# Three reorderings in a decoder mixer: an earlier residual, values ahead of sums, factors ahead of coefficients

## The chip, the cores and the metric

The kernel runs on one core of a Trainium2 chip. The metric is the device time of one execution in microseconds (us). Three timed runs of the kernel before gave 2966.95 us as their median, from 2965.31 to 2973.88. The execution that the profiler recorded took 2971.86 us.

## The reference, cut to what matters

One decoder layer in float32 over x of shape (4, 1024, 256): a state-space mixer, then cross attention on a short context, then a mixture of experts, each behind a layer norm and with a residual. The change touches the mixer alone. For each batch row, 32 heads, 32 states and 16 channels per head it computes:

```
proj = x_normed @ W_in.T                     # gate, value_raw, (dt, k) per head
value = silu(causal_conv4(value_raw));  u = value per head
bc = value @ W_bc.T -> Bz, Bx, Cz, Cx        # each divided by (its norm over the 32 states + eps)
for t:                                       # a two-row state (z, s) per head, state and channel
    S = 1 / (1 + dt*k + dt*dt*A)
    z = S * (z - dt*A*s + dt * Bz*u)
    s = s + dt*z + dt * Bx*u
    y = sum_n Cz*z + Cx*s
x = x + ((y + skip*value) * silu(gate)) @ W_out.T
```

## The kernel before

The mixer works in chunks. A unit u (of 16) holds 64 steps of all 4 batch rows, 256 tokens. Inside a chunk the recurrence is turned into matrices: a 2x2 transition `phi[t]` is evolved step by step on VectorE, the inputs are pulled back through it and the read-outs pushed forward, and a causal 64x64 product takes the place of the scan. A unit is done in four quarters gp = 0 to 3 of 8 heads each; n = 4*u + gp numbers them, and n0 = 4*u. The text calls them quarter 1 to 4.

Every engine has its own program, its order written out by hand, and waits on semaphores.

- **VectorE**, in unit u: `read_out(u, 0)`, `post(u-1, 3)`, `factors(n0+2)`, `ends(u)` (L1066), `inputs(u, 1)`, `read_out(u, 1)`, `residual(u-1)` (L1156), `inputs(u, 2)`, `mask(u, 0)` (L1122), `read_out(u, 2)` with `factors(n0+3)` (L1061) inside it, `post(u, 0)`, `inputs(u, 3)`, `mask(u, 1)`, `read_out(u, 3)`. Then come the 64 steps of the next unit's `phi` (L1004, L1010), with the later masks and posts woven in, and `inputs(u+1, 0)`. `inputs` begins at L1074 and ends at L1088, `read_out` begins at L1096 and ends at L1113, `post` is L1134, L1140 and L1147.
- **TensorE** does one step for each quarter: it turns the inputs (L706), projects a quarter three ahead of the running one (L679, four tiles, between the other pieces), at gp = 0 multiplies the previous unit's result by W_out (`outputs(u-1)`, L772, into PSUM tile `yp`), then causal products (L719), sums of squares for the norms (`summed`, L694), `mixed_states` (L732 to L742, into the same `yp`), `next_states` (L754), the second `summed` and `mixed_values` (L764). `mixed_states(u, 0)` waits for `x1_ready`, as `yp` holds the result that `residual(u-1)` reads. `mixed_values` waits for the mask.
- **ScalarE** copies and squares the projections, makes the norms (L852 to L858) from the sums, scales the coefficients (`coefs`, L823) and makes the decays.
- **SyncE** issues every DMA of the mixer on one queue, in program order. `store_factors(n)` (L568) writes the factors of quarter n to memory. `load_input_factors(n)` waits until the quarter before has used tile `fb` and until the store has landed, and reads them back spread over the partitions (L573, 4 DMAs of 32 partitions, 128 KB each). `load_output_factors(n)` does so for tile `fc`, as soon as the quarter before has used it. `load_coefs(u+1, i)` (L531) is 4 DMAs of 256 KB, `load_sg` (L555) one of 512 KB.

Which quarter is projected ahead matters: in the step of gp = 0 it is quarter 4 of the same unit, and its sums lead to `factors(n0+3)` inside the same unit; in the other steps it belongs to the next unit.

Of the kernel before, what the change touches and what calls it, by code (L numbers as in the profile page):

```python
# [405 lines left out]
def mixer(nc, d, st, wbc, x, x1, x_out, ahead):  # L406

    with ExitStack() as ctx:
# [115 lines left out]
        def _(sp):  # L524
# [4 lines left out]
            def load_coefs(u, i):  # L529
                for j in range(J):  # L530
                    sp.dma_start(coef[N * j:N * j + N, i], heads(par(u, 3 * i), j)).then_inc(w_in, 16)  # L531
# [16 lines left out]
            def load_valt(u):  # L548
                sp.dma_start(valt[:, u % 2], st["valt"][u]).then_inc(valt_in, 16)

            def load_dub(u):
                sp.dma_start(dub[:], st["vtok"][u].rearrange("q s b m -> (q s) b m")).then_inc(dub_in, 16)
# [13 lines left out]
            def store_factors(n):  # L566
                sp.wait_ge(fac_ready, n + 1)
                sp.dma_start(st["fac"][n].rearrange("r (c t) -> c r t", c=4), nr[:]).then_inc(fac_out, 16)  # L568

            def load_factors(dst, signal, n, c0):  # L570
                src = st["fac"][n].rearrange("(c j i) t -> j c (i t)", c=4, j=J)
                for j in range(J):
                    sp.dma_start(dst[N * j:N * j + N].rearrange("p c i t -> p c (i t)"),  # L573
                                 src[j, c0:c0 + 2].unsqueeze(0).broadcast_to([N, 2, 2 * UT])).then_inc(signal, 16)

            def load_input_factors(n):
                if n > 0:
                    sp.wait_ge(in_ready, n)
                sp.wait_ge(fac_out, 16 * (n + 1))
                load_factors(fb, fb_in, n, 0)  # L580

            def load_output_factors(n):
                if n > 0:
                    sp.wait_ge(out_ready, n)
                load_factors(fc, fc_in, n, 2)
# [31 lines left out]
            for u in range(NU):  # L617
                n0 = GP * u
                more = u + 1 < NU
                load_input_factors(n0 + 1)  # L620
                if u > 0:
                    sp.wait_ge(y_full, n0)
                    load_dub(u)
                load_output_factors(n0 + 1)
                if more:
                    if u > 0:
                        sp.wait_ge(post_ready, n0)
                    load_valt(u + 1)
                store_factors(n0 + 2)
                if more:  # L630
                    sp.wait_ge(evolved, u + 1)
                    load_coefs(u + 1, 0)
                load_input_factors(n0 + 2)
                if u > 0:
                    sp.wait_ge(o_full, u)
                    load_sg(u)
                load_output_factors(n0 + 2)
                if more:
                    load_coefs(u + 1, 1)
                if u > 0:  # L640
                    store_x(u - 1)
                store_factors(n0 + 3)
                load_input_factors(n0 + 3)
                load_output_factors(n0 + 3)
                if more:
                    load_small(u + 1)
                if u > 0:
                    sp.wait_ge(x_out, 16 * B * u)
                    load_x(u)
                if not more:  # L650
                    sp.wait_ge(ring_full, 4 * GP * NU)
                    for dst, src in ahead.sources(d, x1):
                        sp.dma_start(dst, src).then_inc(ahead.loaded, 16)
                if more:
                    sp.wait_ge(out_ready, n0 + GP)
                    load_ratio(u + 1)
                    store_factors(n0 + 4)
                    load_input_factors(n0 + 4)
                    load_output_factors(n0 + 4)
                    store_factors(n0 + 5)  # L660
# [3 lines left out]
        def _(pe):  # L664
# [81 lines left out]
            def next_states(u, gp):  # L746
                if gp == 0:
                    pe.wait_ge(dub_in, 16 * (u + 1))
                for v in range(2):
                    for b in range(B):  # L750
                        for j in range(J):
                            q0 = (gp * J + j) * 2 * DH
                            o = yp[N * j:N * j + N, UT + v * P:UT + (v + 1) * P]
                            pe.matmul(o.rearrange("p (i b e) -> p b i e", i=2, b=B)[:, b],  # L754
                                      btt[:, v, b, N * j:N * j + N], dub[:, b, q0:q0 + 2 * DH],
                                      start=False, stop=True, skip_group_check=True)

            def mixed_values(u, gp):
                n = GP * u + gp
                pe.wait_ge(km_ready, n + 1)  # L760
                for b in range(B):
                    for j in range(J):
                        q0 = (gp * J + j) * 2 * DH
                        mm = pe.matmul(yp[N * j:N * j + N, b * L:(b + 1) * L], dub[:, b, q0:q0 + 2 * DH],  # L764
                                       km[:, j, b * L:(b + 1) * L], start=False, stop=True, skip_group_check=True)
                mm.then_inc(y_full, 1)
# [17 lines left out]
            for u in range(NU):  # L784
                for gp in range(GP):
                    un, gn = (u, GP - 1) if gp == 0 else (u + 1, gp - 1)
                    more = un < NU
                    inputs_turned(u, gp)
                    if more:
                        projected(un, gn, 0)  # L790
                        projected(un, gn, 1)
                    if gp == 0 and u > 0:
                        outputs(u - 1)
                    causal_products(u, gp)
                    if more:
                        projected(un, gn, 2)
                        summed(un, gn, 0)
                    mixed_states(u, gp)
                    if more:
                        projected(un, gn, 3)  # L800
                    next_states(u, gp)
                    if more:
                        summed(un, gn, 1)
                    mixed_values(u, gp)
            outputs(NU - 1)

        @block.scalar
# [101 lines left out]
        def _(dve):  # L909
# [243 lines left out]
            def residual(u):  # L1153
                dve.wait_ge(o_full, u + 1)
                dve.wait_ge(x_in, 16 * B * (u + 1))
                V.tensor_tensor(xs[:], yp[:].rearrange("p (q m) -> p q m", q=2), xs[:], ALU.add).then_inc(x1_ready, 1)  # L1156
# [9 lines left out]
            for u in range(NU):  # L1166
                n0 = GP * u
                more = u + 1 < NU
                read_out(u, 0)
                if u > 0:  # L1170
                    post(u - 1, 3, n0 + 1)
                factors(n0 + 2)
                ends(u)
                inputs(u, 1)
                read_out(u, 1)
                if u > 0:
                    residual(u - 1)
                inputs(u, 2)
                mask(u, 0)
                read_out(u, 2, n0 + 3)  # L1180
                post(u, 0, n0 + 3)
                inputs(u, 3)
                mask(u, 1)
                read_out(u, 3)
                if more:
                    evolve(u + 1, 0, 14)
                    weave_from(14)
                    factors(n0 + 4)
                    weave()
                    post(u, 1, n0 + 4, weave)  # L1190
                    weave_end(16)
                    evolve(u + 1, 16, 28)
                    weave_from(28)
                    mask(u, 2)
                    weave()
                    weave_end(29)
                    evolve(u + 1, 29, 42)
                    weave_from(42)
                    accumulate(u + 1, weave)
                    post(u, 2, n0 + 4, weave)  # L1200
                    factors(n0 + 5)
                    weave()
                    weave_end(48)
                    evolve(u + 1, 48, 61)
                    weave_from(61)
                    mask(u, 3)
                    weave()
                    weave_end(62)
                    evolve(u + 1, 62, L)
                    inputs(u + 1, 0)  # L1210
                else:
                    post(u, 1, n0 + 4)
                    mask(u, 2)
                    post(u, 2, n0 + 4)
                    mask(u, 3)
# [1040 lines left out]
```

## Time and profile before

| what | before |
|---|---|
| timed runs, median (lowest to highest) | 2966.95 us (2965.31 to 2973.88) |
| profiled execution, and its span | 2971.86 us, 2970.0 us |
| TensorE busy | 2720.3 us (92%) |
| VectorE busy | 2011.5 us (68%) |
| ScalarE busy | 1008.4 us (34%) |
| mean granted TensorE clock | 0.964 of full speed |

The span runs from the first instruction to the last, some 2 us less than the device time. The shares are means over three stages: the mixer's 16 units lie between 295 us and 1906 us of the span, and the change acts only there. Waits named "issue" are idle time for which the trace names no releaser. A unit is measured from the start of its L1066 to the start of the next one; +13 means 13 us after that start.

### The profile page before, as it was taken

How to read it: one execution, taken by the hardware profiler on the slowest of the kernel's cores; microseconds unless marked ns; L12 is line 12 of the kernel's file. 1: busy time of each engine (PE TensorE's matmuls, PEld its weight loads, DVE VectorE, ACT ScalarE, POOL GpSimd, SP SyncE). 2: the span in 40 equal slices, each digit the busy share in tenths (PEclk: the TensorE clock that was granted, in tenths of full speed). 3: DMA queues.
4: the chain of work that ended last, by engine and by line, in shares of the span. 5: the costliest groups of instructions: out<-in, count | busy, mean ns of one | idle time of the engine just before them, and what ended most of it. 6: DMA issues, size and time to landing. Idle time of an engine off the chain costs nothing. (4 is left out here: it accounts for less than half of the span.)

```text
span 2970.0 us, 89036 instructions
## 1 busy us (share of the span) xinstructions
PE 2720.3 (92%) x37280; PEld 2098.7 (71%) x37280; DVE 2011.5 (68%) x6617; ACT 1008.4 (34%) x2109; POOL 286.7 (10%) x227
## 2 busy tenths in 40 slices
PE   7955999998999998999999999688979999999998
PEld 3434877887887887888788877433336667888887
DVE  7648999998999998999999999555556000111111
ACT  4633333433332343333333333133333212333332
POOL 0000000000000000000000000000000741443434
PEclk9977999999999999999999999789989999999999
DMA  8873444254334425433442443300016233777776
GB/s 279 233 208 98 103 113 119 58 133 106 85 93 120 112 58 133 107 95 82 126 118 75 105 110 87 101 1 1 1 32 265 98 115 105 204 200 197 200 192 184
DMA packets 254961, 360.31 MB, mean 121 GB/s; under 512 B 73211, under 2 KB 177676, under 8 KB 243852
## 3 DMA queue, kind: packets, MB, share of 16 engines
q1 hardware_dynamic: 232140, 329.86, 39.7%
q0 software_dynamic: 22464, 25.31, 4.0%
q8 instruction: 271, 4.44, 0.6%
q14 instruction: 86, 0.70, 0.1%
HBM read 265.15 MB, written 93.55 MB: 121 GB/s over the span
## 5 line engine op out<-in xcount | busy, mean ns | idle before, releaser
L679 PE MATMUL ring<-valt,wbc 128*128 128x256 f32 x4096 | 940.1, 386 | 29.2 <-DMA valt<-valt_scratch 28.5
L679 PEld LDWEIGHTS ring<-valt,wbc 128*128 128x128 f32 x4096 | 774.0, 193 | 138.6 <-issue 31.6
L842 ACT COPY bc<-ring 128x512 f32<-128x512 f32 x256 | 150.0, 586 | 960.8 <-PE ring L679 960.8
L2179 DVE TENSOR_SCALAR f_yr<-fp_y,f_meta 128x256 f32<-128x256 f32 x124 | 54.3, 479 | 420.9 <-PE fp_y L2002 420.9
L1004 DVE TENSOR_TENSOR uu<-phi,coef 128x64 f32<-128x64 f32 x1748 | 314.4, 224 | 4.9 <-issue 0.2
L1010 DVE TENSOR_TENSOR phi<-phi,uu 128x64 f32<-128x64 f32 x1748 | 314.1, 224 | 0.1
L2002 PE MATMUL fp_y<-f_w,f_hT 128*128 128x256 f32 x992 | 230.7, 386 | 7.9
L2070 ACT ACTIVATE f_hT<-fp_h,f_b 128x256 f32<-128x256 f32 x248 | 117.4, 473 | 325.7 <-PE fp_h L1993 325.7
L1883 POOL DMA_INDIRECT out_dram<-f_yr,f_meta x124 | 192.5, 1553 | 351.0 <-DVE f_yr L2179 289.5
L1993 PE MATMUL fp_h<-f_xrt,f_w 128*128 128x256 f32 x992 | 224.3, 380 | 0.9 <-ACT f_xrt L2059 0.9
L1870 POOL COPY f_xn<-f_gk 128x32 f32<-128x32 f32 x3 | 0.7, 243 | 2297.7 <-DVE f_rowid L2167 2294.6
L2002 PEld LDWEIGHTS fp_y<-f_w,f_hT 128*128 128x128 f32 x992 | 183.8, 190 | 44.6 <-ACT f_hT L2070 22.6
L1993 PEld LDWEIGHTS fp_h<-f_xrt,f_w 128*128 128x128 f32 x992 | 188.8, 190 | 26.2 <-issue 1.1
L845 ACT ACTIVATE sq<-ring 128x512 f32<-128x512 f32 x256 | 154.0, 601 | 9.1 <-PE ssp L694 7.3
L719 PEld LDWEIGHTS kp<-bc 32*64 32x64 f32 x8192 | 136.1, 202 | 27.3 <-issue 27.3
L719 PE MATMUL kp<-bc 32*64 32x64 f32 x8192 | 145.1, 284 | 6.2 <-issue 3.5
L742 PEld LDWEIGHTS yp<-bc,hpad 32*32 32x32 f32 x8192 | 128.6, 111 | 30.2 <-issue 30.2
L742 PE MATMUL yp<-bc,hpad 32*32 32x64 f32 x8192 | 141.0, 224 | 6.0 <-issue 5.8
L2120 DVE TENSOR_TENSOR wbc<-fp_y,wbc 128x1024 f32<-128x1024 f32 x8 | 9.8, 1224 | 178.9 <-PE fp_y L1930 178.8
L694 PE MATMUL ssp<-sq,sel 128*32 128x64 f32 x4096 | 85.7, 223 | 49.0 <-ACT sq L845 40.4
L1113 DVE TENSOR_TENSOR bc<-fc,mo 128x512 f32<-128x512 f32 x128 | 125.5, 1064 | 0.0
L1074 DVE TENSOR_TENSOR bc<-bc,fb 128x512 f32<-128x512 f32 x128 | 82.7, 688 | 55.5 <-issue 37.6
(230 smaller groups left out, 3897.6 us busy)
## 6 DMA issues: line engine op xcount, KB each, us to landing
f_w<-in_W_dram SPq DMA_DIRECT2D x128, 512.0 KB, 4.5
coef<-par_scratch SPq DMA_DIRECT2D x128, 256.0 KB, 5.9
fb<-fac_scratch SPq DMA_DIRECT2D x256, 128.0 KB, 3.0
fc<-fac_scratch SPq DMA_DIRECT2D x256, 128.0 KB
xg_scratch<-f_fill SPq DMA_DIRECT2D x16, 1032.0 KB, 16.9
f_xr<-xg_scratch SPq DMA_DIRECT2D x64, 258.0 KB, 4.7
vtok_scratch<-p_vtok SPq DMA_DIRECT2D x32, 512.0 KB, 7.9
dub<-vtok_scratch SPq DMA_DIRECT2D x16, 1024.0 KB, 6.6
```

The costliest lines, as they stand in the source:

```text
L679: mm = pe.matmul(ring[:, p % 2, v * UT:(v + 1) * UT], wbc[:, k, g, first + v, :], valt[:, u % 2, k, :], start=(k == 0), stop=(k == 3))
L719: mm = pe.matmul(kp[L * i:L * i + L, j, b * L:(b + 1) * L], turns(bc[r, gp, v, i, :])[:, :, b], bc[r, gp, 2 + v, i, b * L:(b + 1) * L], st ...
L742: pe.matmul(yp[r, b * L:(b + 1) * L], hpad[r, v, i, b, :], bc[r, gp, 2 + v, i, b * L:(b + 1) * L], start=False, stop=False, skip_group_che ...
L842: nc.scalar.copy(bc[:, gp, first:first + 2, i // 2, :], o).then_inc(bc_ready, 1)
L845: nc.scalar.activation(sq[:, p % 2], o, ACT.Square).then_inc(sq_ready, 1)
L1004: made[k] = mark(V.tensor_tensor(uu[:, :, k].rearrange("p i (g b) -> p i g b", b=B), phi[:, t, ::-1, k, :].rearrange("p i (g b) -> p i g b ...
L1010: ins = V.tensor_tensor(phi[:, t + 1, :, k, :], phi[:, t, :, k, :], uu[:, :, k], ALU.add)
L1113: ins = V.tensor_tensor(bc[:, gp, 2:4, i, :].rearrange("p v (b t) -> p v t b", b=B), split(fc[:, :, i]), split(mo[:, :, i]), ALU.add)
L1883: pool.indirect_dma_start(out, bass.IndirectOffsetOnAxis(ap=meta[:, par, a, 0:1].bitcast(I32), axis=0), yr[:, par, a, :], None, bounds_che ...
L1993: mm = pe.matmul(hp[:, f, 0:RT], w1[:, par, k, f * P:(f + 1) * P], xrt[:, par, k, :], start=(k == 0), stop=(k == 1))
L2002: mm = pe.matmul(yp[:, par, a * DM:(a + 1) * DM], hT[:, par, f, a * P:(a + 1) * P], w2[:, par, f, :], start=(f == 0), stop=(f == 3))
L2070: nc.scalar.activation(hT[:, par, f, 0:RT], hp[:, f, 0:RT], ACT.Gelu, bias=b1[:, par, f:f + 1]).then_inc(hr_ready, 1)
```

## The change

It moves three things and adds or removes no work.

- SyncE: `load_input_factors(n0+2)` goes ahead of the wait for `evolved` and of the four DMAs of `load_coefs(u+1, 0)`. It still waits for the use of `fb` by quarter 2 and for the landing of the store.
- TensorE: in the steps of gp = 1 to 3, `mixed_values` goes ahead of the second `summed`. At gp = 0 the order stays.
- VectorE: `residual(u-1)` goes ahead of `read_out(u, 1)`.

```diff
                 store_factors(n0 + 2)
+                load_input_factors(n0 + 2)
                 if more:
                     sp.wait_ge(evolved, u + 1)
                     load_coefs(u + 1, 0)
-                load_input_factors(n0 + 2)
...
                     next_states(u, gp)
+                    if gp > 0:
+                        mixed_values(u, gp)
                     if more:
                         summed(un, gn, 1)
-                    mixed_values(u, gp)
+                    if gp == 0:
+                        mixed_values(u, gp)
...
                 inputs(u, 1)
-                read_out(u, 1)
                 if u > 0:
                     residual(u - 1)
+                read_out(u, 1)
                 inputs(u, 2)
```

## Rows read from the trace of the kernel before

**Rows 1.** Stretches (us): length, busy of PE, PEld, DVE, ACT, POOL; units 0, 10, 11.
```profile
295.10:396.00 100.90, 95.65 (x1979) 81.57 (x1978) 96.88 (x350) 38.04 (x83) 0.00 (x0) 0.98 0.37 95
...
1325.20:1428.50 103.30, 97.66 (x1982) 83.36 (x1983) 97.36 (x350) 36.59 (x81) 0.00 (x0) 0.97 0.40 102
1428.50:1529.00 100.50, 94.54 (x1981) 80.84 (x1980) 97.25 (x350) 36.76 (x81) 0.00 (x0) 1.00 0.41 105
...
sum 1539.60, PE 1458.54 PEld 1242.66 DVE 1459.39 ACT 552.43 POOL 0.00; mean PE 97.24 PEld 82.84 DVE 97.29 ACT 36.83 POOL 0.00
```

**Rows 2.** Waits of VectorE from 295 to 1906 us: total us, times, longest.
```profile
DVE bc L1074 <- issue: 37.6, 16, 3.0
DVE bc L1074 <- DMA fb<-fac_scratch: 17.4, 14, 3.3
DVE nr L1061 <- ACT nr L858: 14.9, 10, 2.5
```

**Rows 3.** Waits of TensorE in the same stretch.
```profile
PE yp L732 <- DVE xs L1156: 33.2, 14, 3.0
PE ssp L694 <- ACT sq L845: 29.0, 61, 0.5
PE ssp L694 <- issue: 8.6, 4, 2.9
```

**Rows 4.** Timeline of unit 10 (starts at 1325.2): start, us, engine, line, what, idle before.
```profile
1325.12 3.72 PE L772 MATMUL yp<-wout,sg 128*128 128x256 f32 x16
...
1326.43 2.85 SPq L531 DMA_DIRECT2D coef<-par_scratch  x4
...
1331.08 1.92 SPq L573 DMA_DIRECT2D fb<-fac_scratch  x4
...
1337.53 0.68 DVE L1156 TENSOR_TENSOR xs<-yp,xs 128x512 f32<-128x512 f32 x1
1337.71 1.72 SPq L573 DMA_DIRECT2D fc<-fac_scratch  x4
1338.26 1.22 PE L732 MATMUL yp<-valt,skip 128*128 128x256 f32 x2 [3.03 <-DVE xs L1156]
1339.23 1.29 DVE L1074 TENSOR_TENSOR bc<-bc,fb 128x512 f32<-128x512 f32 x2 [1.03 <-DMA fb<-fac_scratch]
...
1345.32 1.29 DVE L1096 TENSOR_TENSOR fc<-fc,pinv 128x512 f32<-128x512 f32 x2
...
1348.87 0.65 PE L694 MATMUL ssp<-sq,sel 128*32 128x64 f32 x32 [0.48 <-ACT sq L845]
...
1350.77 3.29 ACT L823 ACTIVATE coef<-coef,nega 128x256 f32<-128x256 f32 x8
1350.90 0.23 DVE L1061 TENSOR_TENSOR nr<-nr,pq 128x64 f32<-128x64 f32 x1 [1.88 <-ACT nr L858]
...
1353.27 1.74 SPq L573 DMA_DIRECT2D fb<-fac_scratch  x4
...
1357.85 1.29 DVE L1074 TENSOR_TENSOR bc<-bc,fb 128x512 f32<-128x512 f32 x2 [2.19 <-issue]
1357.98 2.37 PE L719 MATMUL kp<-bc 32*64 32x64 f32 x128
```

**Rows 5.** Timeline of unit 11 (starts at 1428.5).
```profile
1441.39 1.27 DVE L1074 TENSOR_TENSOR bc<-bc,fb 128x512 f32<-128x512 f32 x2
...
1451.42 0.23 DVE L1061 TENSOR_TENSOR nr<-nr,pq 128x64 f32<-128x64 f32 x1 [0.27 <-ACT nr L858]
```

**Rows 6.** Timeline of unit 0 (starts at 295.1), which has no residual.
```profile
312.92 0.65 PE L694 MATMUL ssp<-sq,sel 128*32 128x64 f32 x32 [0.48 <-ACT sq L845]
```

**Rows 7.** Stretches of unit 10; last columns: granted clock, DMA share, GB/s.
```profile
1326.20:1331.00 4.80, 4.80 (x142) 4.15 (x140) 4.80 (x11) 0.42 (x3) 0.00 (x0) 1.00 1.02 271
1331.00:1337.20 6.20, 4.23 (x48) 3.38 (x48) 6.20 (x11) 1.19 (x2) 0.00 (x0) 1.00 1.01 219
...
1339.20:1346.20 7.00, 7.00 (x141) 5.88 (x140) 6.97 (x13) 0.00 (x0) 0.00 (x0) 0.65 0.90 232
```

**Rows 8.** Tile fb from 1840 to 1844 us: unit 15, which loads no coefficients.
```profile
L573 SPq DMA_DIRECT2D fb<-fac_scratch x4: 308/427/428, 1840.5 to 1841.8; - x4
...
DMA to landing us min/median/max: 2.4/2.8/3.0
```

**Rows 9.** Waits of SyncE's DMA queue from 295 to 1906 us.
```profile
SPq L579 <- DMA fac_scratch<-nr: 140.0, 62, 4.6
```

## The prediction

> **What bounds the kernel now.** I read the busy shares of the page first, then cut the mixer into its units by stretches, then asked each engine for its waits, and last followed one unit in the timeline. The page alone misleads: TensorE is busy 92% of the span and VectorE 68%, but the experts at the end pull these apart. In the 15 full units of the mixer the two are equal: a unit takes 1539.6 / 15 = 102.64 us, TensorE is busy 97.24 us of it and VectorE 97.29 us [rows 1]. Neither is full. The shortest unit (number 11) takes 100.50 us with the same VectorE work (97.25 us), the one before it 103.30 us. So a unit is VectorE's work plus what VectorE waits, and the reader should look for its waits.
>
> There are three [rows 2]. Quarter 4's `inputs` waits 37.6 us in all, 16 times, 2.35 us each ("issue" here is the landing of `fb`: the DMAs are issued at 1353.27 and L1074 starts at 1357.85 [rows 4]). Quarter 3's `inputs` waits for `fb` 17.4 us. `factors(n0+3)` waits for ScalarE's norm 14.9 us, 10 times. Per unit these are 2.35, 1.16 and 0.99 us, 4.50 of the 5.35 us of idle VectorE.
>
> The third has its cause on TensorE. There L732 waits for the residual 33.2 us in 14 units, 3.0 us at most [rows 3]. In unit 10 the wait is 3.03 us, and in the 7 us behind it the granted clock is 0.65 on average, so part of that stretch ran at 1.2 in place of 2.4 GHz, after full clock before the wait [rows 7]. The second sums come at 1348.87, +23.7, and the norm keeps VectorE waiting for 1.88 us [rows 4]. Unit 0 has no residual: its sums come at +17.8 [rows 6], 5.9 us earlier.
>
> **The change part by part.**
>
> *Residual earlier.* L1156 costs 0.68 us wherever it stands. `outputs` ends at 1325.12 + 3.72 = 1328.84, +3.6, and VectorE would reach the residual after `inputs(u, 1)`, when quarter 2's L1088 is done and SyncE may issue `fb`, about +5.8 (1331.08 [rows 4]). So it finds its result ready; behind a slow start of TensorE it waits some tenths, and `read_out(u, 1)` with it. `mixed_states` is reached by TensorE about +10 and no longer waits: 3.03 us of wait go in unit 10, and the slow clock behind them. With sums at unit 0's +17.8 instead of +23.7 the norm is ready near +20; VectorE asks for it at 1451.42 - 1428.50 = +22.9 in unit 11 [rows 5]. So the whole 0.99 us per unit goes where nothing else holds TensorE. Something does in some units: stalls of L694 without a releaser, 8.6 us in 4 cases, up to 2.9 us [rows 3]. I leave 2.6 us of norm waits in the mixer, 0.17 us per unit; bounds are 0 and the present 0.99.
>
> What is late next on TensorE: `mixed_values(u, 0)` waits for the mask, but behind the sums, so the norm doesn't feel it.
>
> *Values ahead of sums in quarters 2 to 4.* The second sums wait 0.48 us for ScalarE's squares in almost every step, 29.0 us in all [rows 3]. The 0.6 us of `mixed_values` now fill that hole, worth up to 0.5 us times 3 per unit on TensorE, and delay the sums by under 0.2 us. TensorE with 97.24 us of work isn't the bound once the residual's wait is gone, so I count 0, between a gain of nothing and a loss of 0.2 us per unit should a norm be late.
>
> *Quarter 3's factors first.* SyncE's program order is now: store, `fb` (4 issues, 1.9 us), coefficients (4 issues, 1.05 MB), `sg` (0.52 MB), `fc`, the second coefficients. `fb` can go at +5.8 as now, but finds no megabyte of coefficients ahead of it. In unit 15, which has none, the four are issued from 1840.5 and the last lands at 1841.8 + 3.0 = 1844.8, 4.3 us after the first issue [rows 8]. So `fb` is there at +10.1, while VectorE wants it at 1441.39 - 1428.50 = +12.9 [rows 5]. The wait of 1.16 us per unit goes.
>
> What it delays: the coefficients, from 1326.43 to about 1333, behind which stand `sg` and `fc` of the same quarter. From +1 to +12 the DMA engines are full (share 1.01 to 1.02 at 219 to 271 GB/s [rows 7]); the order of the bytes is a trade. `fc` is wanted at L1096, 1345.32 - 1339.23 = 6.09 us behind L1074, so at 12.9 + 6.1 = +19.0. Supply: 5.8 us until the issue, 4.3 - 0.52 MB / 225 GB/s = 2.0 us of fixed delay, then `fb`, coefficients, `sg` and `fc`, 0.52 + 1.05 + 0.52 + 0.52 = 2.62 MB at 225 GB/s (between the two fuller stretches' 219 and 232), 11.6 us: +19.4. That is 0.4 us late. Some stores land late (SyncE waits 140.0 us for 62 of them, 2.3 us each but up to 4.6 [rows 9]), for which I add 0.4 us on the mean: 0.8 us per unit. The lower end is 0 (at 271 GB/s the bytes take 9.7 us, +17.5); the upper is 2.0, if the stores are as late as the longest ones in most units.
>
> The Trainium skill (DMA: Bandwidth & Descriptors, section on queues, rings and completion order) says that on each DMA engine the descriptors of a queue are consumed in ring order, and that a semaphore's increment lands only after every earlier write of that engine. By that rule `fc` can't overtake the coefficients now ahead of it. The full stretches above are what one would see with it, but no row of this trace shows the overtaking or its absence.
>
> The coefficients' own reader: L823 starts at 1350.77 (+25.6) and needs both halves. The second half moves back by about 1 us with the bytes, to near +24.5, while ScalarE is now ready near +20.5. It delays the copies that the next causal products need, at 1357.98 (+32.8) now, some 3 us earlier after the change; 24.5 + 3.3 + 1.0 = +28.8 still precedes that. Were this cover gone, TensorE would wait, and VectorE reads that product only after `inputs(u, 3)`, from about +35.
>
> *Quarter 4's `fb`.* From L1061 at 1350.90 to L1074 at 1357.85 lie 6.95 us, a round trip of store and load through memory with 4.8 us of VectorE work beside it [rows 4]; nothing shortens it. L1061 now comes before the delayed DMAs have drained, so I add 0.2 us (0 to 0.6).
>
> *Sum per unit.* Gone: 1.16 + 0.99 = 2.15 us. New or left: 0.8 + 0.17 + 0.2 = 1.17. Net 0.98 us, times 15 units 14.7 us. Unit 15 has no coefficients to delay, no wait for `fb` and no projections ahead: 0. The profiled execution's 2971.86 us becomes 2957; it lies 4.9 us above the median of the timed runs, from which 2966.95 - 14.7 = 2952 us.
>
> **The rivals.**
>
> *The factors of the read-out arrive in time, and TensorE never holds the norm.* Then all 2.15 us go, 32 us, and 2935 us come out. For it: unit 11 comes near that now. Against it: the 2.62 MB between +5.8 and +19.0 need an average that only one stretch shows.
>
> *The wait moves whole to `fc`.* Place: L1096 of quarter 3. Price: at 2.0 us per unit plus 0.6 us for the last round trip and 0.17 us, 2.77 us against 2.15 gone, +9 us, 2976 us. It decides from 1.78 us of wait at L1096 (2.15 - 0.17 - 0.2) on; below that the change still pays. For it: the queue is full, and the idle DMA time from about +3 to +7, when the coefficients used to flow, is lost bandwidth. Against it: the 2.0 us need a late store in most units.
>
> *TensorE stays late.* Its wait moves rather than goes, from the residual to the mask or to quarter 1's inputs, the clock falls there, and the norm comes as late as now. Then 0.99 us stay and the net is 0.16 us per unit, 2 us: 2965 us. For it: the residual's wait is in 14 units, the norm's in 10, and the stalls without a releaser remain. Against it: unit 0, with its sums at +17.8. The Trainium skill (TensorE: Matmul & The Clock Gate, part 1) has the throttled clock as the default that activity lifts, which speaks for this rival; the clock of 0.65 behind unit 10's wait agrees.
>
> **How the numbers follow.** About 0.3%, 9 us, is what a measurement of this kernel can tell from no change. The forecast (gain of 5 to 24 us) gets 0.52, the full gain 0.18, the wait at `fc` 0.16, late TensorE 0.14. Faster by over 9 us are the full gain and four fifths of the forecast, 0.60; slower by over 9 us half of the `fc` rival and a little more, 0.10; the rest, 0.30, is within. The range from 2933 to 2970 us takes in the full gain, late TensorE and the mild half of `fc`.
>
> **What would show it.** L732 waits for L1156 no more; L694 at +17 to +19 in units after the first; the norm's wait at L1061 under 3 us in all; quarter 3's L1074 without a wait; a new wait at L1096 for `fc` of some 12 us in all; quarter 4's wait still 2.2 to 2.6 us. Wrong it would be if L1096 waits over 1.8 us per unit, if units stay at 102.6 us with those waits gone, or if the residual itself waits for L772.

## The result, and the profile after

The changed kernel is slower: 2975.32 us (median of 20 runs, 2966.83 to 2982.31) against 2966.13 us of the kernel before in the same comparison (20 runs, 2961.94 to 2975.59), a ratio of 1.0025 with a 95% interval of 1.0015 to 1.0035. The forecast was 2952 us. The profiled execution took 2974.24 us, its span is 2972.4 us. The two profiled spans differ by only 2.4 us, as the one of before took 6.6 us longer behind the first 15 units of the mixer (1135.3 against 1128.7 us); within these units the traces differ as the medians do.

All lines of VectorE's program stand 3 further down: L1066 is now L1069, L1074 L1077, L1096 L1099, L1061 L1064 and L1156 L1159. The waits of VectorE in the mixer (295 to 1920 us; total us, times, longest), beside [rows 2]:

```profile
DVE bc L1077 <- issue: 37.5, 16, 3.2
DVE fc L1099 <- DMA fc<-fac_scratch: 35.3, 15, 4.2
...
DVE nr L1064 <- ACT nr L861: 5.0, 2, 3.9
```

Quarter 4's wait is what it was (37.5 against 37.6 us). Quarter 3's wait for `fb`, 17.4 us before, is gone from the list. The wait for the norm fell from 14.9 to 5.0 us. And a wait that wasn't there, for `fc` at the first instruction of quarter 3's read-out, holds 35.3 us, in each of the 15 units that load coefficients. Gone are 17.4 + 9.9 = 27.3 us, new are 35.3 us: 8 us more.

The same for TensorE, beside [rows 3]:

```profile
PE kp L706 <- DVE bc L1091: 26.2, 10, 4.2
PE ring L679 <- issue: 15.9, 6, 4.9
PE yp L742 <- issue: 11.5, 10, 3.9
PE kp L719 <- ACT btt L869: 10.2, 10, 1.7
...
PE ssp L694 <- ACT sq L848: 5.0, 11, 0.5
```

The wait of L732 for the residual (33.2 us) has left the list, and the wait for ScalarE's squares fell from 29.0 to 5.0 us. What TensorE gained it now waits at L706, for quarter 1's inputs of the next unit: TensorE is ahead, VectorE sets the pace.

The units, in the stretches' view (columns as in [rows 1]; the second line is all 15):

```profile
395.20:497.80 102.60, 97.18 (x1986) 82.90 (x1985) 97.31 (x350) 36.76 (x81) 0.00 (x0) 0.98 0.40 103
...
295.00:1843.70 1548.70, 1461.71 (x29759) 1240.07 (x29757) 1458.88 (x5220) 552.27 (x1218) 0.00 (x0) 0.98 0.40 101
```

1548.7 / 15 = 103.25 us per unit against 102.64. VectorE's work is the same, 1458.88 against 1459.39 us: the 9.1 us by which the 15 units grew are all waiting. Unit 1 in the timeline (it starts at 395.2), beside unit 10 of before in [rows 4]:

```profile
396.46 3.62 PE L772 MATMUL yp<-wout,sg 128*128 128x256 f32 x16
...
400.90 0.68 DVE L1159 TENSOR_TENSOR xs<-yp,xs 128x512 f32<-128x512 f32 x1
401.01 1.72 SPq L573 DMA_DIRECT2D fb<-fac_scratch  x4
...
402.77 2.65 SPq L531 DMA_DIRECT2D coef<-par_scratch  x4
...
408.11 1.27 DVE L1077 TENSOR_TENSOR bc<-bc,fb 128x512 f32<-128x512 f32 x2
408.30 1.73 SPq L573 DMA_DIRECT2D fc<-fac_scratch  x4
...
414.98 0.66 PE L764 MATMUL yp<-km,dub 128*32 128x64 f32 x31
...
416.54 1.29 DVE L1099 TENSOR_TENSOR fc<-fc,pinv 128x512 f32<-128x512 f32 x2 [2.27 <-DMA fc<-fac_scratch]
...
419.70 3.30 ACT L826 ACTIVATE coef<-coef,nega 128x256 f32<-128x256 f32 x8 [3.20 <-DMA coef<-par_scratch]
420.16 0.22 DVE L1064 TENSOR_TENSOR nr<-nr,pq 128x64 f32<-128x64 f32 x1
```

The residual finds its result (L772 ends at 400.08, L1159 starts at 400.90). Quarter 3's `inputs` start at +12.9 without a wait. Then L1099 waits for `fc` until +21.3, and `factors(n0+3)` comes at +25.0. That the norm is ready early (the sums end by 415) is of no use: VectorE isn't there yet.

What the DMA engines do in that unit (the last two columns are DMA share and GB/s), and in the same unit of before, which starts at 396.0:

```profile
399.20:402.20 3.00, 3.00 (x134) 2.55 (x132) 3.00 (x8) 0.00 (x0) 0.00 (x0) 1.00 0.07 18
402.20:405.20 3.00, 3.00 (x16) 2.66 (x15) 3.00 (x6) 0.00 (x0) 0.00 (x0) 1.00 0.85 242
405.20:417.00 11.80, 11.07 (x322) 9.23 (x321) 9.53 (x16) 3.45 (x8) 0.00 (x0) 1.00 1.04 239
```

```profile
400.00:403.00 3.00, 3.00 (x133) 2.56 (x131) 3.00 (x8) 0.00 (x0) 0.00 (x0) 1.00 1.06 236
403.00:406.00 3.00, 3.00 (x19) 2.65 (x15) 3.00 (x6) 0.00 (x0) 0.00 (x0) 1.00 1.00 216
```

From +4 to +7 the engines are full before (share 1.06) and idle after (0.07). SyncE stands at quarter 3's `fb`, whose buffer is free only at +5.8, and all behind it in its program waits, the coefficients included, though they could go. The bytes that stand ahead of `fc` are the same in both orders. What changed is 3 us in which next to none move.

The trace also records when the pieces of a DMA landed: 16 landings for each, 64 for the four DMAs of `fc`. On the mean of units 1 to 14, the middle one of the 64 comes at +16.0 before and at +18.5 after, the last one at +18.7 before and at +21.5 after. VectorE wants `fc` at +19.0. So most of `fc` is still in time, and the last few pieces, some 3 us behind the middle one, are not.

A second thing moved with the first. SyncE may issue `fc` only when quarter 2's read-out has used the tile, and the residual now stands ahead of that read-out: `fc` is issued at +13.1 (408.30) in place of +12.5 (1337.71 in [rows 4]).

### The profile page after: what moved, and what is told of

Read it like the earlier page. It is cut to its first block and busy times, and to the rows that moved or that the text cites. A ratio compares the mean times of both kernels' runs of the same rounds, so it can differ in the third digit from the quotient of the medians.

```text
span 2972.4 us, 89036 instructions
## 1 busy us (share of the span) xinstructions
PE 2720.7 (92%) x37280; PEld 2094.4 (70%) x37280; DVE 2011.1 (68%) x6617; ACT 1009.1 (34%) x2109; POOL 286.8 (10%) x227
## 5 line engine op out<-in xcount | busy, mean ns | idle before, releaser
L679 PE MATMUL ring<-valt,wbc 128*128 128x256 f32 x4096 | 954.8, 390 | 45.5 <-DMA valt<-valt_scratch 29.5
L679 PEld LDWEIGHTS ring<-valt,wbc 128*128 128x128 f32 x4096 | 781.9, 195 | 161.0 <-issue 48.0
L1007 DVE TENSOR_TENSOR uu<-phi,coef 128x64 f32<-128x64 f32 x1748 | 305.3, 214 | 4.9 <-issue 0.2
L1013 DVE TENSOR_TENSOR phi<-phi,uu 128x64 f32<-128x64 f32 x1748 | 304.4, 213 | 0.1
L719 PE MATMUL kp<-bc 32*64 32x64 f32 x8192 | 144.6, 283 | 15.6 <-ACT btt L869 10.2
L742 PEld LDWEIGHTS yp<-bc,hpad 32*32 32x32 f32 x8192 | 121.5, 106 | 35.2 <-issue 35.2
L742 PE MATMUL yp<-bc,hpad 32*32 32x64 f32 x8192 | 133.8, 217 | 11.5 <-issue 11.5
L706 PE MATMUL kp<-ident,bc 128*128 128x128 f32 x512 | 85.9, 316 | 46.8 <-DVE bc L1091 46.1
L1924 PE MATMUL fp_y<-f_ws,f_hT 128*128 128x256 f32 x512 | 113.0, 379 | 0.0
```

What stands on the lines that cost most here:

```text
L679: mm = pe.matmul(ring[:, p % 2, v * UT:(v + 1) * UT], wbc[:, k, g, first + v, :], valt[:, u % 2, k, :], start=(k == 0), stop=(k == 3))
L719: mm = pe.matmul(kp[L * i:L * i + L, j, b * L:(b + 1) * L], turns(bc[r, gp, v, i, :])[:, :, b], bc[r, gp, 2 + v, i, b * L:(b + 1) * L], st ...
L742: pe.matmul(yp[r, b * L:(b + 1) * L], hpad[r, v, i, b, :], bc[r, gp, 2 + v, i, b * L:(b + 1) * L], start=False, stop=False, skip_group_che ...
L1007: made[k] = mark(V.tensor_tensor(uu[:, :, k].rearrange("p i (g b) -> p i g b", b=B), phi[:, t, ::-1, k, :].rearrange("p i (g b) -> p i g b ...
L1013: ins = V.tensor_tensor(phi[:, t + 1, :, k, :], phi[:, t, :, k, :], uu[:, :, k], ALU.add)
L1924: mm = pe.matmul(yp[:, a // 2, (a % 2) * DM:(a % 2 + 1) * DM], hT[:, e, f, a * P:(a + 1) * P], ws2[:, e, f, :], start=(e == 0 and f == 0 a ...
```

## The experiments

Theory A: the loss is SyncE's part, through `fc`; the rest gains. Theory B: TensorE's wait only moved, and its clock and stalls make the loss. The first four kernels take the three parts singly, and the two without SyncE's part together; they share one comparison (kernel before 2966.19 us).

**SyncE's part alone.**

```diff
                 store_factors(n0 + 2)
+                load_input_factors(n0 + 2)
                 if more:
                     sp.wait_ge(evolved, u + 1)
                     load_coefs(u + 1, 0)
-                load_input_factors(n0 + 2)
```

> Only SyncE's part of the change: quarter 3's fb ahead of the coefficients. Theory A (the loss is the DMA order: fc of quarter 3 now stands behind a megabyte of coefficients): the wait at read_out's first instruction for fc is there as in the changed kernel, about 35 us in all against 17.4 us of fb waits gone, TensorE's wait for the residual stays at 33 us, and the time is 2970 to 2982 us, at or above the changed kernel's 2975. Theory B (the loss comes from TensorE, whose wait moved to the next unit's inputs with a lower clock behind it): without the two other parts this kernel gains the fb wait, 2948 to 2962 us.

Measured: 2987.13 us, ratio 1.0070 (1.0053 to 1.0087). VectorE's waits in its trace:

```profile
DVE bc L1074 <- issue: 38.9, 16, 3.2
DVE fc L1096 <- DMA fc<-fac_scratch: 24.1, 14, 2.8
DVE nr L1061 <- ACT nr L858: 18.3, 7, 3.8
```

This part alone makes a loss of 21 us, more than the 16 us that I had allowed theory A at most. The `fc` wait is smaller than the 35 us expected, the norm's stays, as TensorE still waits for the residual: 24.1 + 18.3 against 17.4 + 14.9 us. These waits are some 10 us more than before and don't account for the whole loss: the profiled execution (2979.53 us) is the fastest of the six, and its 15 units took 11.1 us longer than before. Here `fc` is issued at +12.5, as before; that may be why it is less late than in the changed kernel, but no run takes these 0.6 us alone.

**VectorE's part alone.**

```diff
                 inputs(u, 1)
-                read_out(u, 1)
                 if u > 0:
                     residual(u - 1)
+                read_out(u, 1)
```

> Only VectorE's part: residual(u-1) ahead of read_out(u, 1). Theory A: the waits for ScalarE's norm fall from 14.9 us to under 5 us, the fb waits of quarter 3 stay near 17 us, no wait for fc: 2951 to 2960 us. Theory B: TensorE's wait turns up at the mask and at quarter 1's inputs and the norm stays late: 2964 to 2976 us.

Measured: 2946.86 us, ratio 0.9934 (0.9917 to 0.9951).

```profile
DVE bc L1074 <- issue: 36.5, 16, 3.1
DVE bc L1074 <- DMA fb<-fac_scratch: 16.6, 14, 3.7
...
DVE nr L1061 <- ACT nr L858: 2.4, 1, 2.4
```

Quarter 3's `fb` wait stays, the norm's falls from 14.9 to 2.4 us. TensorE's wait did move, as theory B has it (L706 waits 16.4 us, L764 for the mask 11.1 us), but the norm is early and the time falls. The gain is 19 us, 4 us more than theory A allowed at most; theory B falls. What the 4 us are is open.

**TensorE's part alone.**

```diff
                     next_states(u, gp)
+                    if gp > 0:
+                        mixed_values(u, gp)
                     if more:
                         summed(un, gn, 1)
-                    mixed_values(u, gp)
+                    if gp == 0:
+                        mixed_values(u, gp)
```

> Only TensorE's part: mixed_values ahead of the second sums in quarters 2 to 4. Both theories: the waits for ScalarE's squares fall from 29 us to about 8 us (quarter 1 keeps its own), VectorE's waits stay, the time is within 4 us of the kernel before (2962 to 2970 us). A loss of over 4 us would speak for theory B.

Measured: 2963.84 us, ratio 0.9998 (0.9986 to 1.0010). TensorE's wait for the squares, 29.0 us before, is 7.2 us, and it waits for quarter 1's inputs instead, 15.5 us (4.5 us before, in 3 cases):

```profile
PE kp L706 <- DVE bc L1091: 15.5, 12, 2.9
...
PE ssp L694 <- ACT sq L848: 7.2, 15, 0.5
```

**Both without SyncE's part.** The two edits above together; SyncE as before.

> The change without SyncE's part: residual and mixed_values moved, the coefficients ahead of quarter 3's fb as before. Theory A: no wait for fc, fb waits about 17 us as before, norm waits under 5 us: 2951 to 2960 us, 15 to 24 us under the changed kernel. Theory B: 2970 to 2980 us, as the changed kernel.

Measured: 2951.47 us, ratio 0.9946 (0.9929 to 0.9963). The `fb` wait of quarter 3 is 11.1 us where about 17 were expected, there is none for `fc` and none for the norm. So the change contains about 15 us of gain, and SyncE's part turns it into a loss of 9: it costs 24 us here and 21 us alone. Singly, the three parts add up to about nothing (ratios 0.9934, 0.9998 and 1.0070), and together they cost 9 us; the intervals are too wide to tell whether this difference is real.

The next question was what in SyncE's order makes `fc` late. Theory H: the idle DMA engines. Theory O: the place of the coefficients behind `fb`, so that each of their DMAs moved back costs its share. Four kernels with the residual and the values moved share a comparison (kernel before 2963.66 us). Three of them split the first half of the coefficients, k DMAs ahead of `fb` and 4 - k behind it (J is 4):

```diff
                 store_factors(n0 + 2)
                 if more:
                     sp.wait_ge(evolved, u + 1)
-                    load_coefs(u + 1, 0)
+                    load_coefs(u + 1, 0, 0, k)
                 load_input_factors(n0 + 2)
+                if more:
+                    load_coefs(u + 1, 0, k, J)
```

**k = 3.**

> As the split into two and two, but three DMAs of coefficients ahead of fb and one behind it. Theory H: the hole is full, fc in time, fb behind 0.79 MB lands near +12 to +13: fb waits 2 to 8 us in all, 2938 to 2949 us. Theory O: a quarter of the fc waits, 8 to 10 us, 2948 to 2956 us.

**k = 2.**

> All three parts, but two of the four DMAs of the first half of the coefficients go ahead of quarter 3's fb and two behind it. Theory H (fc is late because the DMA engines idle from about +4 to +7 while SyncE waits for fb's buffer; the bytes ahead of fc are the same in every order): the two fill the hole, fc is in time, fb too: waits at quarter 3's first input instruction and for fc both under 5 us in all, 2936 to 2946 us. Theory O (fb or the coefficients' order itself decides, a later coefficient makes fc later): about half of the changed kernel's fc waits remain, 15 to 20 us, 2952 to 2964 us.

**k = 1.**

> As the split into two and two, but one DMA of coefficients ahead of fb and three behind it. Theory H: 0.26 MB fill 1.1 us of a hole of some 3 us, so about 2 us of DMA time stay lost and fc is late by about 1 us per unit: fc waits 10 to 20 us, 2945 to 2960 us. Theory O: three quarters of the fc waits, 25 to 28 us, 2962 to 2972 us.

Measured, with the two ends of the series, the kernel without SyncE's part (k = 4) and the changed kernel (k = 0), which were compared with the kernel before on other occasions, so the ratios are what to compare. The waits are VectorE's in the mixer; the landings are the middle and the last of `fc`'s 64, on the mean of units 1 to 14:

| k | time, us | ratio (95% interval) | wait for fb, us | wait for fc, us | fc lands at, us |
|---|---|---|---|---|---|
| 4 | 2951.47 | 0.9946 (0.9929 to 0.9963) | 11.1 | none | 16.6, 18.7 |
| 3 | 2938.65 | 0.9912 (0.9899 to 0.9925) | 4.5 | 1.4 | 16.7, 18.7 |
| 2 | 2943.86 | 0.9934 (0.9921 to 0.9947) | 1.5 | 6.3 | 17.1, 19.3 |
| 1 | 2955.82 | 0.9970 (0.9959 to 0.9982) | 0.2 | 13.8 | 17.4, 20.1 |
| 0 | 2975.32 | 1.0025 (1.0015 to 1.0035) | none | 35.3 | 18.5, 21.5 |

The profiled execution of k = 3 (2945.60 us) is the slowest of its five; its first 15 units are still the shortest of the series, 1515.2 us against 1520.4, 1518.1, 1529.1 and 1548.7 us for k = 4, 2, 1 and 0. The `fc` waits of k = 2 and k = 1:

```profile
DVE fc L1101 <- DMA fc<-fac_scratch: 6.3, 8, 1.6
```

```profile
DVE fc L1101 <- DMA fc<-fac_scratch: 13.8, 11, 3.8
```

The waits for `fc` are not a straight line from 35.3 us down, as theory O wanted (26, 18 and 9 us for k = 1, 2 and 3): they are 13.8, 6.3 and 1.4 us, and all three times lie in theory H's ranges and outside theory O's. H missed one point: at k = 2 it expected under 5 us of waits for `fc`. The first DMAs put ahead save most. That speaks for H but doesn't yet take the coefficients' place out of it. For that, something else had to fill the idle time.

**Another DMA in the idle time.** The changed kernel with `sg` ahead of `fb`; all four coefficient DMAs stay behind `fb`.

```diff
                 store_factors(n0 + 2)
+                if u > 0:
+                    sp.wait_ge(o_full, u)
+                    load_sg(u)
                 load_input_factors(n0 + 2)
                 if more:
                     sp.wait_ge(evolved, u + 1)
                     load_coefs(u + 1, 0)
-                if u > 0:
-                    sp.wait_ge(o_full, u)
-                    load_sg(u)
                 load_output_factors(n0 + 2)
```

> The changed kernel with one DMA moved: sg (512 KB, ready to go from about +4) goes ahead of quarter 3's fb; all four DMAs of coefficients stay behind fb. The bytes ahead of fc are the same. Theory H (the idle hole): sg fills some 2 us of it, so fc lands about 1.5 to 2 us earlier than in the changed kernel, fc waits fall from 35 us to 5 to 18 us, 2946 to 2962 us. Theory O (the coefficients' place decides): fc waits stay above 28 us, 2966 to 2980 us.

Measured: 2947.16 us, ratio 0.9938 (0.9920 to 0.9957; kernel before 2964.53 us). Its wait for `fc`, and the stretch from +4 to +7 of its unit 1 (which starts at 396.8):

```profile
DVE fc L1099 <- DMA fc<-fac_scratch: 3.0, 5, 1.1
```

```profile
400.80:403.80 3.00, 3.00 (x133) 2.58 (x132) 3.00 (x8) 0.00 (x0) 0.00 (x0) 1.00 0.50 168
```

With the engines half busy in that stretch in place of 0.07, the wait for `fc` falls from 35.3 to 3.0 us, though every coefficient still goes behind `fb`. Theory O falls, H stands. The fall is larger than expected (5 to 18 us): 32.3 / 15 = 2.2 us per unit for about 1.3 us of idle time filled in this stretch. The landings split it: the middle one of `fc` comes at +17.0 in place of +18.5, 1.5 us earlier and about the idle time filled, the last one at +18.9 in place of +21.5, 2.6 us earlier. So the last pieces also trail less, by 1.1 us; why they do is open.

**All coefficients behind `fc`.**

```diff
                 store_factors(n0 + 2)
-                if more:
-                    sp.wait_ge(evolved, u + 1)
-                    load_coefs(u + 1, 0)
                 load_input_factors(n0 + 2)
...
                 load_output_factors(n0 + 2)
                 if more:
+                    sp.wait_ge(evolved, u + 1)
+                    load_coefs(u + 1, 0)
                     load_coefs(u + 1, 1)
```

> All three parts, but the whole first half of the coefficients goes behind quarter 3's fc, just ahead of the second half. Now nothing but fb and sg stand ahead of fc: both theories expect no wait for fc and none for quarter 3's fb. The bytes come later: 2.1 MB behind fc keep the engines full until about +28, so the store for quarter 4 lands late and its fb too: quarter 4's wait rises from 2.3 to 4 to 6 us per unit, and ScalarE waits for the coefficients. 2960 to 2990 us.

Measured: 2978.42 us, ratio 1.0050 (1.0037 to 1.0063).

```profile
DVE bc L1076 <- issue: 81.4, 16, 6.3
...
DVE fc L1098 <- DMA fc<-fac_scratch: 1.4, 2, 1.1
```

`fc` is in time, and the debt comes due at quarter 4's `fb`, 81.4 / 16 = 5.1 us per unit in place of 2.3. All eight DMAs of coefficients now stand between `fc` and quarter 4's store and load, as expected, and quarter 4 is late; ScalarE's copies are late too (TensorE's L718 waits 62.7 us for them).

**The best order without TensorE's part.** Residual moved and k = 3.

> The residual moved and three of the four DMAs of coefficients ahead of fb, without TensorE's part. Both theories: TensorE's part is worth nothing, so this kernel is within 6 us of the split into three and one with it, 2934 to 2946 us; over 2948 us would show that mixed_values ahead of the sums is worth something once the other waits are gone.

Measured: 2937.20 us, ratio 0.9908 (0.9889 to 0.9927), the same as with TensorE's part (0.9912). Each beats the kernel before of its own comparison, by 27 us here and by 25 us with TensorE's part; by the ratios both are some 34 us faster than the changed kernel.

## Why the prediction was wrong, point by point

- *VectorE sets the unit's time, by three waits*: borne out. VectorE's work is unchanged, and the growth of the 15 units is its waits.
- *Residual earlier*: borne out in what it removes. L732 waits no more, the residual finds its result, and the norm's wait is 5.0 us where I had left 2.6. Moved alone, it leaves 2.4 us and gives 19 us; the 0.99 us per unit were 15. In the changed kernel the early norm doesn't help, as L1064 comes late for `fc`. What the prediction missed is that the residual's 0.68 us do not cost the same wherever they stand: ahead of the read-out they hold back the issue of `fc` by 0.6 us.
- *Values ahead of sums*: 0 forecast, 0 measured (0.9998), with the squares' waits gone as said.
- *Quarter 3's factors first, what it removes*: borne out. The 1.16 us per unit of `fb` wait went.
- *Quarter 3's factors first, what it delays*: this step failed. The term was 0.8 us per unit at L1096, with 2.0 us as its upper end; it measured 35.3 / 15 = 2.35 us, past both. I let `fc` land at +19.4, as if all of it came when 2.62 MB were through at 225 GB/s. The rate was not the fault: in unit 1 the engines moved 242 and 239 GB/s, and the middle landing, at +18.5, is earlier than forecast. But VectorE waits for the last one, and that came at +21.5. The sum had no term for the 3 us between the two; in the trace of before they were already 2.7 us, where the last landing, at +18.7, was just in time. In unit 1, by 416.54, when the last of `fc` was there, 3.0 us x 242 + 11.3 us x 239 = 3.4 MB had moved, up to 0.8 MB of it from later transfers. A rate over all 16 engines gives the time when the bytes are through on the average, not when one transfer's last piece lands. Why a few pieces trail is open.
- The same step also told the cause wrongly, "behind which stand `sg` and `fc`": the coefficients stood ahead of `fc` before, too. The idle DMA time was the cause, as filling it with `sg` showed. The sum, which starts at +5.8, has it in it, but only a rival names it, as lost from +3 to +7.
- *Quarter 4's `fb`, 0.2 us more*: 0; 37.5 us against 37.6.
- *ScalarE's reader of the coefficients*: it waits now (3.20 us in unit 1, 47.1 us in 13 units against 3.2 us in one before), and the causal products behind it wait for its copies, 10.2 us in 10 units; VectorE waits for those products hardly at all, as the cover said.
- *The rivals*: the second, the wait moved whole to `fc`, is what happened, with its place and its sign; 1.78 us was given as the point from which it costs, and 2.35 us came. That its price of +9 us meets the measured +9.2 us is in part luck: 0.6 us per unit of it were quarter 4's, which did not rise, while the norm and `fc` waited longer than it said; the measured terms give 2.35 + 0.33 - 2.15 = 0.53 us per unit, 8 us. I gave it 0.16, since I took its condition to be late stores. It needed none: `fb` was issued at +5.8, the earliest that the order allows, in 14 of the 16 units. The third rival had one half right: TensorE's wait moved to quarter 1's inputs (26.2 us), but where the residual was moved alone the norm did not come late for it.

## What to carry to other kernels

A DMA moved ahead in an in-order program carries its wait with it: ask what the queue moves while the issuer stands at that wait, and put DMAs that are ready ahead of it, as many as fill the wait. The bytes ahead of a later transfer may be unchanged and it still comes late by the time lost. A reader that waits for all of a transfer waits for its last piece, so take the landings of the kernel as it is and see how much room the last one has. And try the parts of a bundled change alone: here one was worth -19 us, one 0, and one +21.

## What the runs showed of the hardware

The last piece of a transfer lands later than the mean rate of the DMA engines says: in unit 1, 3.4 MB had moved where 2.6 MB were queued up to it, and on the mean of units 1 to 14 the last of `fc`'s 64 landings came some 3 us behind the middle one (2.7 us in the kernel before, 1.9 us with `sg` in the idle time). The mean granted clock didn't rise when TensorE lost its wait for the residual in the changed kernel (0.962 after, 0.964 before), where the waiting moved to L706, 26.2 us. With the residual moved alone, it was 0.965 to 0.970 in six runs, against 0.961 to 0.967 in the 17 runs of before. And TensorE's stalls without a releaser moved and grew, at L679 from 0.7 us to 15.9 us in 6 cases of up to 4.9 us; none of the runs tells what they wait for.
